# Constant products into an unused PSUM bank while TensorE waits, in the last group of a decoder

## What was changed

A helper on TensorE issues `count` products of a bf16 identity with the constant band mask, 128x128 by 128x512, into a bank, each starting and stopping its own sum. It is called ahead of waits in the experts and self attention of the last group (4, 8, 6, 2 and 4 products) and in its cross layer (5, 10, 2, 18, 4, 22, and 3 ahead of each of four waits). Nothing reads what they write: the bank is `win_ps[0]`, and in one place `two_ps[0]` between two of its uses.

```diff
+            def keep_clock(bank, count):
+                for _ in range(count):
+                    pe.matmul(bank[:], ident_b[:], band_b[:].unsqueeze(1).broadcast_to([P, PAIRS, KW]), start=True, stop=True)
+
 ...
+                final = after_scan and g == G - 1
 ...
                 pe.matmul(two_ps[0][:], w_down[:, EXPERTS - 1], scaled[0], start=False, stop=True).then_inc(sem("moe_ps"), 1)
                 yield
+                if final:
+                    keep_clock(win_ps[0], 4)
                 pe.wait_ge(sem("squares_two"), g * 2 + 1)
                 mean(two_ps[1][:], squares["two"][:]).then_inc(sem("var_two"), 1)
                 yield
+                keep_clock(two_ps[0], 8 if final else 0)
                 pe.wait_ge(sem("normed_two"), g * 2 + 1)
 ...
                 mm.then_inc(sem("as_ps"), 1)
                 yield
+                if final:
+                    keep_clock(win_ps[0], 6)
                 pe.wait_ge(sem("self_w"), g + 1)
 ...
+                if final:
+                    keep_clock(win_ps[0], 2)
                 pe.wait_ge(sem("self_wT"), g + 1)
 ...
+                if final:
+                    keep_clock(win_ps[0], 4)
                 pe.wait_ge(sem("squares_two"), g * 2 + 2)
 ...
                 mm.then_inc(sem("ctxT2_ps"), 1)
                 yield
+                if last:
+                    keep_clock(win_ps[0], 5)
                 pe.wait_ge(sem("ctxT2"), g + 1)
                 pe.wait_ge(sem("normed_two"), g * 2 + 2)
 ...
+                if last:
+                    keep_clock(win_ps[0], 10)
                 pe.wait_ge(sem("cross_exp"), g + 1)
 ...
+                if last:
+                    keep_clock(win_ps[0], 2)
                 pe.wait_ge(sem("cross_wT"), g + 1)
 ...
+                if last:
+                    keep_clock(win_ps[0], 18)
                 pe.wait_ge(sem("ri"), g + 1)
 ...
+                if last:
+                    keep_clock(win_ps[0], 4)
                 pe.wait_ge(sem("x5"), g + 1)
                 pe.wait_ge(sem("xqT"), g + 1)
 ...
+                if last:
+                    keep_clock(win_ps[0], 22)
                 pe.wait_ge(sem("h_pre"), g * NB + NB)
                 for b in range(NB + 1):
                     if b:
+                        if last:
+                            keep_clock(win_ps[0], 3)
                         pe.wait_ge(sem("hqT"), g * NB + b)
```

## What the kernel has to compute

```python
x = _layernorm(x + scan(x))
x = _layernorm(x + windowed_attention(x, ctx))
x = _layernorm(x + experts(x))            # shared expert + top 2 of 8
x = _layernorm(x + self_attention(x))     # causal
x = _layernorm(x + cross_attention(ctx, ctx, x, mask))
x = _layernorm(x + bitlinear(gelu(bitlinear(x, w1, b1)), w2, b2))
```

## Where the time went without the edit

| | |
|---|---|
| time, median of 3 (lowest to highest) | 1211.68 us (1211.38 to 1213.33) |
| profiled execution: its time, its span | 1211.52 us, 1209.8 us |
| busy share of the span: TensorE, VectorE, ScalarE, GpSimd | 72%, 86%, 66%, 47% |
| mean granted TensorE clock | 0.836 |
| granted clock, from 1150, 1160, 1170, 1180, 1190, 1200 us, 10 us each | 0.92, 0.67, 0.67, 0.50, 0.50, 0.50 |
| pieces of TensorE in the chain of waits that ran at half clock after 1141 us: L816 and L817; L534; L868 to L883; one of L902; four of L916; four of L909 | 2.07 + 1.45; 2.07; 1.13 + 2.07 + 0.43 + 1.71 + 1.72; 0.62; 3.71; 2.45 us |
| a lone bf16 product of 512 columns: L876 in the chain at 1046 us (clock 1.00), L902 at 1184 us (clock 0.50) | 0.32 us, 0.63 us |

### One profiled run, no edit

One profiled execution on the slowest core, in us unless ns is written; L12 is line 12 of the kernel. 1 busy time (PEld: TensorE's weight loads), 2 busy tenths in 40 slices (PEclk: granted clock), 3 DMA queues, 4 the chain that ended last, 5 costly groups with the idle time before them and its releaser, 6 DMA issues. The chain is left out here.

```text
span 1209.8 us, 15823 instructions
## 1 busy us (share of the span) xinstructions
PE 869.4 (72%) x5653; PEld 421.4 (35%) x5662; DVE 1043.8 (86%) x1505; ACT 795.3 (66%) x1165; POOL 571.7 (47%) x207
## 2 busy tenths in 40 slices
PE   6362786489748975898668974898577875987752
PEld 2120242134324432353334433443333333544331
DVE  4999898979998999899998999899998999476644
ACT  2553564387748775787758884887767674786733
POOL 4389584667454645365355636366336526200000
PEclk9575797589969996799869996899779686998975
DMA  6000000000000000000000000000000000000000
GB/s 166 1 9 0 9 10 1 9 9 2 1 0 20 1 1 0 27 12 1 1 26 11 0 0 0 26 11 0 0 18 12 1 1 9 12 1 9 12 9 9
DMA packets 29289, 13.56 MB, mean 11 GB/s; under 512 B 7512, under 2 KB 28848, under 8 KB 29232
## 3 DMA queue, kind: packets, MB, share of 16 engines
q1 hardware_dynamic: 17600, 8.77, 2.6%
q10 hardware_dynamic: 11632, 4.04, 1.3%
HBM read 10.71 MB, written 2.10 MB: 11 GB/s over the span
## 5 line engine op out<-in xcount | busy, mean ns | idle before, releaser
L512 POOL TENSOR_TENSOR y_sum<-y_sum,read 128x1024 f32<-128x1024 f32 x128 | 476.3, 3721 | 347.9 <-DVE read L1378 346.1
L1365 DVE TENSOR_TENSOR_SCAN state<-decay,drive 128x1024 f32<-128x1024 f32 x128 | 295.0, 2304 | 2.9 <-ACT decay L1019 1.3
L1019 ACT ACTIVATE decay<-delta,a_neg 128x1016 f32<-128x1016 f32 x128 | 144.4, 1137 | 55.5 <-DVE state L1365 43.3
L1354 DVE TENSOR_TENSOR drive<-du,b_ps 128x1024 f32<-128x1024 f32 x128 | 155.5, 1215 | 10.8 <-PE b_ps L625 8.6
L929 ACT ACT_TABLE_LOAD x118 | 151.4, 1283 | 12.4 <-issue 10.3
L1378 DVE TENSOR_TENSOR read<-state,c_ps 128x1024 f32<-128x1024 f32 x128 | 155.2, 1212 | 0.3
L521 POOL TENSOR_TENSOR k_heads<-kT,head_mask 128x1280 f32<-128x1280 f32 x32 | 82.5, 2577 | 143.3 <-PE win_ps L693 92.7
L628 PE MATMUL c_ps<-bc_split,sel 96*128 96x512 bf16 x128 | 59.4, 464 | 112.8 <-DVE read L1378 112.7
L628 PEld LDWEIGHTS c_ps<-bc_split,sel 96*128 96x128 bf16 x128 | 13.1, 102 | 172.2 <-DVE read L1378 147.1
L625 PE MATMUL b_ps<-bc_split,sel 96*128 96x512 bf16 x128 | 58.6, 458 | 18.4 <-DVE bc_split L1343 13.5
L693 PE MATMUL win_ps<-k_heads,qT 64*32 64x512 f32 x512 | 68.9, 608 | 0.0
(11 more groups left out here) (334 smaller groups left out, 1817.8 us busy)
## 6 DMA issues: line engine op xcount, KB each, us to landing
x_in<-in_x SPq DMA_DIRECT2D x8, 256.0 KB, 2.9
ctx_win<-in_ctx SPq DMA_DIRECT2D x8, 256.0 KB, 2.8
out_x<-out_tok SPq DMA_DIRECT2D x8, 256.0 KB, 2.2
ctx_tok<-in_ctx ACTq DMA_DIRECT2D x7, 256.0 KB, 2.9
last_tiles<-in_L_attn_conv_w SPq DMA_DIRECT2D x1, 512.0 KB, 5.0
last_tiles<-in_L_ffn_w ACTq DMA_DIRECT2D x2, 256.0 KB
w_down<-in_L_ffn_down_w ACTq DMA_DIRECT2D x1, 512.0 KB
w_up<-in_L_ffn_up_w SPq DMA_DIRECT2D x1, 512.0 KB, 6.5
```

Of the source, the lines that this page charges most:

```text
L512: pool.tensor_tensor(y_sum[:], y_sum[:], read[:, n % 2], ALU.add).then_inc(sem("y_sum"), 1)
L1019: act.activation(decay[:, n % 2, :, 1:], delta[:].rearrange("p h (b t) -> p (h b) t", b=NB)[:, :, 1:], ACT.Exp, scale=a_neg[:, n:n + 1]).t ...
L1354: dve.tensor_tensor(drive[:], du[:], b_ps[:].unsqueeze(1).broadcast_to(both), ALU.mult).then_inc(sem("drive"), 1)
L1365: dve.tensor_tensor_scan(state[:, n % 2].rearrange("p h t -> p (h t)"), decay[:, n % 2].rearrange("p s t -> p (s t)"), drive[:].rearrange( ...
```

## Measured

New time over old: 0.9955, so close to no change.

The changed kernel takes 1204.94 us (median of 5, 1204.48 to 1206.95) beside 1211.95 us of the kernel before on the same chip: ratio 0.9955, 95% interval 0.9940 to 0.9969, 7.0 us less. The profiled execution has a span of 1203.1 us beside 1209.8 us, and a mean granted clock of 0.851 beside 0.836.

What follows compares the result with a forecast made beforehand. The prediction took the end as one chain with TensorE at half clock: 70% of 9.7 us is 6.8 us, less 1.0 us for six fillers, about 5.8 us gained. It forecast 1206.0 us, range 1201.5 to 1210.5 us.

Steps and rivals of the forecast that it cites:

- What bounds the end: Last group's layers: one chain across engines, where TensorE's short bursts run at low clock after idle time between them.
- The sum of the gains: Chain after 1141 us: 9.7 us from full clock, taken at 70% as 6.8 us, less 1.0 us, about 5.8 us.
- halving: Chain pieces at half clock after 1141 us sum to 19.4 us; at full clock about half, 9.7 us, would go.
- The discount for falls: Whole chain: only 70% of 9.7 us taken, as the clock can fall in idle stretches and needs work to rise.
- The six that cost: Ahead of the self attention transposes, with no idle time: six fillers push them by up to 1.9 us, charged 1.0 us.
- The fall of the clock: Ahead of the two long waits' ends: perhaps 2 to 3 us left idle, in which the clock can fall again.
- The slower end: Fillers in the waits: clock stays at half, they outlast their waits, about 1218 us; slower by over 0.2% has chance 0.08.

## Looking back

### Why the prediction was right in direction and range, and which of its terms were off

**What bounds the end.** The prediction said that the last group's layers are one chain, on which TensorE's short bursts run at half clock because it waits between them, and that constant products in those waits give the clock back. That is the main cause of the 7.0 us gained. In the kernel before, from 1165 us on the granted clock had been mostly 0.50; in the changed kernel it was 1.00 up to the last product in all but about 4 us, and eight equal products of the cross layer went from 2.07 to 1.17 us. With the same number of added products of 8 columns each, the kernel took 1211.5 us, 1.0006 of the kernel before: it is the work in the waits that counts, not the instructions. The Trainium skill says in "TensorE: Matmul & The Clock Gate", section "What's actually happening", that "the default state is throttled, and activity releases the throttle"; the trace agrees, with 0.50 where TensorE had idled and 1.00 where it was kept busy.

**The sum of the gains: two terms that were mis-sized.** The prediction halved 19.4 us of pieces at half clock to 9.7 us, and took 70% of it, 6.8 us, for falls of the clock and the work that it needs to rise. Read from the two traces, the query and key products of the self attention brought 1.20 us, the mean behind it 0.91 us, the cross attention up to its norm statistics 2.82 us, and the last four rounds of transposes and output products 2.54 us. A fifth stretch, from the transposes ahead of the hidden layer to its rounding, shrinks from 11.35 to 10.54 us, 0.81 us, in the three runs in which the clock held there (without the six, with 28 in place of 18, and with 28 and 32). Together the full clock is worth 8.3 us, 85% of 9.7 us. So halving was too much, by 1.4 us: four output products went from 0.61 to 0.40 us and a block of eight from 2.07 to 1.17 us; not to 0.89 us, which the prediction had read where TensorE was busy right up to them; and in the merge ScalarE's 1.15 us came onto the chain. The discount for falls was meant to take 2.9 us; the one fall took 0.8 us. The two errors stood against each other, so the closeness of the sum is in part luck.

**The six that cost.** The prediction charged 1.0 us for the six products ahead of the self attention transposes, where TensorE had no idle time. The stretch up to the self attention's residual grew by 1.21 us; with the six alone left out, the self attention's residual came 1.22 us earlier, while the mean behind it kept its 1.12 us. So this group only lost time.

**The fall of the clock.** The prediction expected 2 to 3 us of idle time behind the two largest groups, the 18 and the 22, and said that the clock could fall there. Idle were 2.80 and 2.69 us, and in the profiled execution the clock fell behind the first: the four fillers that follow took 1.60 us in place of 1.03 us, and held up the first product of the hidden layer, which ran at half clock too. Up to the rounding this cost 0.76 us (11.30 us in place of 10.54 us), nearly all that the full clock is worth there. With 28 in place of 18 the clock held there and fell behind the 22 instead, where it cost 1.28 us; but it did the same, for 1.19 us, with 18 and the six left out, so that the ten more products held it is not shown. Each was profiled in one execution. Only with both waits nearly full (28 and 32) was no fall seen, and that kernel took 1202.91 us, 0.9936 of the kernel before.

**The slower end.** The prediction gave 1218 us for fillers that stay at half clock and outlast their waits. It didn't come, as the clock was up when most of them began. The mechanism is real: with the 22 left out the clock was at 0.50 when the last rounds began, the three fillers took 1.49 us in place of 0.81 us, and a round lasted 2.59 us, longer than the 2.27 us that it takes at half clock with no filler. That kernel took 1207.43 us (1203.27 to 1209.07), still less than the kernel before.

**The net.** 8.3 us less 1.2 us for the six and 0.8 us for the fall is 6.3 us from the experts' residual to the end, beside 5.8 us forecast. The medians show 7.0 us, with 1204.94 us beside the 1206.0 us forecast; in the profiled pair 0.36 us of the difference arose ahead of any work that waits for an added product.

### What to carry to other kernels

Where a chain of engines ends a kernel and the granted clock reads 0.50 there, constant products in TensorE's waits can pay, but count them per wait: fill a wait nearly to its end at full clock, and put none where TensorE has no idle time. Check every wait of the chain in the trace after, and in more than one execution if you can: with one long wait filled, the clock fell behind the other that was left idle. Don't forecast half of every duration: use the same instruction's duration where it ran at the other clock, behind a wait like its own.

### What the runs showed of the hardware

- Long rows of 512-column bf16 products cost less each than a lone one: 28 took 6.21 us and 18 took 4.05 us at clock 1.00, so ten more took 2.16 us, 0.216 us each, beside 0.32 us for a lone one. The Trainium skill states 215.7 ns from start to start in "TensorE: Matmul & The Clock Gate", section "Wait — 56ns, not 53.3ns?"; the trace agrees.
- The same idle stretch doesn't always end in a fall. Behind the 18 and the 22, TensorE was idle for 2.63 to 2.80 us six times in the profiled executions of the changed kernel and its variants, and the clock fell behind four of them; it fell behind none of the three that were left at 0.47 to 0.64 us. Behind the same 2.80 us it fell in the changed kernel and held in the run in which the six ahead of the self attention transposes were left out. What decides between the two was not tried.
- Executions of nearly the same program differ by up to 1.2 us ahead of the first edit: the experts' residual began between 1136.12 and 1137.29 us in the profiled runs. A part of 1 us is therefore read from the tail of a trace, not from medians of five.
